# Attention and channel-mix kernel: the order of the work before the first sequence and in the first turn

## What was changed

- The prologue's PE order becomes half of m, transposes of one chunk of x, other half, other chunk; t's high passes run chunk by chunk (high x, then low x), and v's weights are transposed after them. ACT and DVE follow in that order.
- v's bias is loaded as a column into `bias_v`, not as rows transposed on PE with those of q and k; the bias transposition waits for q and k alone.
- ACT sums v's rows after it has shifted k's rows and normalised a tile; `kf` is split later.
- POOL loads the mixing coefficients before the first inverse deviation, and in turn 0 squares relu before the inverse deviation of sequence 2.
- `project_t` waits for relu chunk by chunk; one warm-up product less.

```diff
-    WARM_UP = 9
+    WARM_UP = 8
...
+        bias_v = sb("bias_v", [P, NC])
...
             def project_t(b):
                 pe.wait_ge(x_lo_ready, 2 * b + 2)
-                if b > 0:
-
-                    pe.wait_ge(relu_ready, 2 * b)
                 for d in range(NC):
+                    if b > 0:
+
+                        pe.wait_ge(relu_ready, 2 * b - 1 + d)
...
-                for n in QKV:
+                for n in ("q", "k"):
                     pe.wait_ge(b_loaded[n], 16)
...
-                if c == 0:
-                    last.then_inc(m_ready, 1)
-                    transpose_x(0)
-            last.then_inc(w_ready, 1)
-            pe.wait_ge(w_shifted["v"], 2)
-            transpose_w("v")
-
-            pe.wait_ge(shift_ready, 2)
+                last.then_inc(m_ready if c == 0 else w_ready, 1)
+                pe.wait_ge(xn_ready, 4)
+                transpose_x_chunk(c).then_inc(x0T_ready if c == 0 else xT_ready, 1)
+
+            pe.wait_ge(shift_ready, 1)
...
                 t_pass(c, w_hi, x_hi, c == 0, False)
-            for c in range(NC):
                 pe.wait_ge(x_lo_ready, c + 1)
                 t_pass(c, w_hi, x_lo, False, False)
+            pe.wait_ge(w_shifted["v"], 2)
+            transpose_w("v")
...
             normalise(0, (3,))
-            upper_w("kf")
+            totals("v")
             sc.wait_ge(m_ready, 1)
             nc.scalar.activation(w_hi["m"][:, 0, :], psum[:, M_BANK[0], 0:D], ACT.Copy, scale=W_SCALE["m"]).then_inc(m_hi_ready, 1)
-            upper_x(0)
-            for c in range(NC):
-                upper_x_chunk(0, c)
+            sc.wait_ge(x0T_ready, 1)
+            upper_x_chunk(0, 0)
             sc.wait_ge(w_ready, W_AT["m"])
             nc.scalar.activation(w_hi["m"][:, 1, :], psum[:, M_BANK[1], 0:D], ACT.Copy, scale=W_SCALE["m"]).then_inc(w_hi_ready, 1)
+            sc.wait_ge(xT_ready, 1)
+            upper_x_chunk(0, 1)
+            upper_w("kf")
             upper_w("v")
...
-            for n, b_in in (("q", bq), ("k", bk), ("v", bv)):
+            for n, b_in in (("q", bq), ("k", bk)):
...
+            gp.dma_start(bias_v[:, :], bv.rearrange("(o p) -> p o", p=P), allow_slow_non_contiguous=True).then_inc(b_loaded["v"], 16)
...
-            inverse_deviation(0)
             for n, m_in in (("k", mu_k), ("r", mu_r)):
                 gp.dma_start(mu[n][:, :], m_in.rearrange("(p c) -> p c", c=NC)).then_inc(mu_loaded, 16)
+            inverse_deviation(0)
...
             for b in range(B):
-                if b == 0:
-                    inverse_deviation(2)
                 if 0 < b < B - 1:
                     add_mix(b - 1)
...
                     nc.gpsimd.tensor_tensor(act[:, o, :], relu[:, o, :], relu[:, o, :], ALU.mult).then_inc(act_ready, 1)
+                if b == 0:
+
+                    inverse_deviation(2)
```

More of the change, by code:

```diff
@@ L117, in attention_and_channel_mix_kernel @@
         QKV = {"q": 0, "k": 1, "v": 2}
-        bias_rows = sb("bias_rows", [3 * NC, P])
+        bias_rows = sb("bias_rows", [2 * NC, P])
+        bias_v = sb("bias_v", [P, NC])
         shift = sb("shift", [P, 3, NC])
@@ L124, in attention_and_channel_mix_kernel @@
         scratch = {"q": gate[0][:, 0:2, :], "k": gate[0][:, 2:4, :], "v": relu[:, 0, :].rearrange("p (c o) -> p c o", o=D)}
-        sb("filler_d", [P, 40])
+        sb("filler_d", [P, 38])
         w_hi, w_lo = {}, {}
@@ L172, in attention_and_channel_mix_kernel @@
         xn_ready = sem("xn_ready")
-        xT_ready = sem("xT_ready")
+        xT_ready, x0T_ready = sem("xT_ready"), sem("x0T_ready")
         squares_moved, xT_made = sem("squares_moved"), sem("xT_made")
@@ L201, in attention_and_channel_mix_kernel @@
         W_AT = {n: i + 1 for i, n in enumerate(W_BANK)}
+        W_HI_AT = {"m": 1, "kf": 2, "v": 3, "r": 4, "vf": 5}
         W_LO_AT = {"m": 1, "v": 2, "kf": 3, "r": 4, "vf": 5}
@@ L207, in attention_and_channel_mix_kernel, with biases_of @@
         W_SCALE = {"m": 1.0, "v": 1.0, "kf": 1.0, "r": 1.0, "vf": 0.5}
-        def bias_of(names):
-            at = NC * QKV[names[0]]
-            return psum[:, BIAS_BANK, at:at + NC * len(names)].rearrange("p (n o) -> p n o", o=NC)
+        def biases_of(names):
+            if names == ("v",):
+                return bias_v[:, :]
+            return psum[:, BIAS_BANK, 0:2 * NC].rearrange("p (n o) -> p n o", o=NC)
         def by_chunk(n):
@@ L304, in halves, with transpose_x_chunk @@
                 return hi[:, c, cols], lo[:, c, cols]
+            def transpose_x_chunk(c):
+                for i in range(NT):
+                    last = nc.tensor.transpose(psum[:, XT_BANK[c], i * P:(i + 1) * P],
+                                               features(xn[:, i, :])[:, c], ident[:, :])
+                return last
             def transpose_x(b):
@@ L311, in transpose_x @@
                 for c in range(NC):
-                    for i in range(NT):
-                        last = nc.tensor.transpose(psum[:, XT_BANK[c], i * P:(i + 1) * P],
-                                                   features(xn[:, i, :])[:, c], ident[:, :])
+                    last = transpose_x_chunk(c)
                 last.then_inc(xT_ready, 1)
@@ L350, in transpose_biases @@
             def transpose_biases():
-                for n in QKV:
+                for n in ("q", "k"):
                     pe.wait_ge(b_loaded[n], 16)
-                nc.tensor.transpose(psum[:, BIAS_BANK, 0:3 * NC], bias_rows[:, :], ident[0:3 * NC, 0:3 * NC]).then_inc(bias_ready, 1)
+                nc.tensor.transpose(psum[:, BIAS_BANK, 0:2 * NC], bias_rows[:, :], ident[0:2 * NC, 0:2 * NC]).then_inc(bias_ready, 1)
             pe.wait_ge(warm_zeroed, 1)
@@ L387, in _ @@
                 else:
-                    pe.wait_ge(w_hi_ready, W_AT["m"])
+                    pe.wait_ge(w_hi_ready, W_HI_AT["m"])
                 pe.wait_ge(x_hi_ready, c + 1)
                 t_pass(c, w_hi, x_hi, c == 0, False)
-            for c in range(NC):
                 pe.wait_ge(x_lo_ready, c + 1)
                 t_pass(c, w_hi, x_lo, False, False)
+            pe.wait_ge(w_shifted["v"], 2)
+            transpose_w("v")
             for c in range(NC):
@@ L520, in _, with totals @@
             sc.preload_act_table(ACT.Exp)
-            for n in ("q", "k", "v"):
+            def totals(n):
                 sc.wait_ge(w_loaded[n], 16)
@@ L526, in _ @@
                                          accum_out=row_total[:, QKV[n], o:o + 1]).then_inc(total_ready, 1)
+            totals("q")
+            totals("k")
             def upper_x(b):
@@ L731, in lower_w @@
             def lower_w(n):
-                dv.wait_ge(w_hi_ready, W_AT[n])
+                dv.wait_ge(w_hi_ready, W_HI_AT[n])
                 nc.vector.scalar_tensor_tensor(out=w_lo[n][:, :, :], in0=by_chunk(n), scalar=W_SCALE[n], in1=f32(w_hi[n][:, :, :]),
@@ L738, in prepare @@
                 nc.vector.tensor_scalar(neg_mean_w[:, these, :], row_total[:, these, :], -1.0 / D, None, ALU.mult).then_inc(mean_ready, 1)
-                dv.wait_ge(bias_ready, 1)
+                if names == ("v",):
+                    dv.wait_ge(b_loaded["v"], 16)
+                else:
+                    dv.wait_ge(bias_ready, 1)
                 dv.wait_ge(mean_ready, at)
-                nc.vector.scalar_tensor_tensor(out=shift[:, these, :], in0=bias_of(names), scalar=UNIT,
-                                               in1=neg_mean_w[:, these, :], op0=ALU.mult, op1=ALU.add).then_inc(shift_ready, 1)
+                out = shift[:, these, :] if len(names) > 1 else shift[:, QKV[names[0]], :]
+                mean = neg_mean_w[:, these, :] if len(names) > 1 else neg_mean_w[:, QKV[names[0]], :]
+                nc.vector.scalar_tensor_tensor(out=out, in0=biases_of(names), scalar=UNIT, in1=mean,
+                                               op0=ALU.mult, op1=ALU.add).then_inc(shift_ready, 1)
                 dv.wait_ge(shift_ready, at)
@@ L765, in _ @@
                                            in1=f32(w_hi["m"][:, 0, :]), op0=ALU.mult, op1=ALU.subtract).then_inc(m_lo_ready, 1)
-            for c in range(NC):
-                lower_x(0, c)
+            lower_x(0, 0)
+            dv.wait_ge(w_hi_ready, W_HI_AT["m"])
+            nc.vector.scalar_tensor_tensor(out=w_lo["m"][:, 1, :], in0=psum[:, M_BANK[1], 0:D], scalar=W_SCALE["m"],
+                                           in1=f32(w_hi["m"][:, 1, :]), op0=ALU.mult, op1=ALU.subtract).then_inc(w_lo_ready, 1)
+            lower_x(0, 1)
             dv.wait_ge(mu_loaded, 32)
@@ L770, in _ @@
                 nc.vector.tensor_scalar(mu_left[n][:, :], mu[n][:, :], -1.0, 1.0, ALU.mult, ALU.add).then_inc(mu_left_ready, 1)
-            dv.wait_ge(w_hi_ready, W_AT["m"])
-            nc.vector.scalar_tensor_tensor(out=w_lo["m"][:, 1, :], in0=psum[:, M_BANK[1], 0:D], scalar=W_SCALE["m"],
-                                           in1=f32(w_hi["m"][:, 1, :]), op0=ALU.mult, op1=ALU.subtract).then_inc(w_lo_ready, 1)
```

## The computation

```python
xn = (x - mean(x)) / sqrt(var(x) + 1e-5)
k, q, v = xn @ Wk.T + bk, xn @ Wq.T + bq, xn @ Wv.T + bv
attn = softmax(where(causal, q @ k.T * 256 ** -0.5, -inf)) @ v
x_prev = xn shifted down by one row, zeros first
xr, xk = mu_r * xn + (1 - mu_r) * x_prev, mu_k * xn + (1 - mu_k) * x_prev
ffn = sigmoid(xr @ W_r.T) * (square(relu(xk @ W_k.T)) @ W_v.T)
out = x + attn + ffn
```

## Where the time went without the edit

| What | Value |
|---|---|
| Time, median of 3 (lowest to highest) | 355.47 us (355.41 to 355.92) |
| Profiled execution: time, span | 355.94 us, 354.1 us |
| PE busy | 348.5 us (98%) |
| DVE, ACT, POOL busy | 308.8, 271.1, 212.4 us |
| PE's waits for other engines or DMA | 1.2 us for `act_lo`, 1.2 us for the first memset, 0.3 us for v's bias |
| First half of m starts on PE | 9.71 us |
| First v projection starts on PE | 15.84 us |
| Granted PE clock | 1.00 in all stretches read |

### Profiler output for the unedited kernel

One profiled execution on the slowest core, in us unless ns is written; L12 is line 12 of the kernel. 1 busy time (PEld: TensorE's weight loads), 2 busy tenths in 40 slices (PEclk: granted clock), 3 DMA queues, 4 the chain that ended last, 5 costly groups with the idle time before them and its releaser, 6 DMA issues.

```text
span 354.1 us, 7104 instructions
## 1 busy us (share of the span) xinstructions
PE 348.5 (98%) x2441; PEld 325.0 (92%) x2441; DVE 308.8 (87%) x672; ACT 271.1 (77%) x609; POOL 212.4 (60%) x178
## 2 busy tenths in 40 slices
PE   8999899999999999999999999999999999999996
PEld 6899899999899999989999998999999999999996
DVE  3799998989989899999989999898899989687855
ACT  4889779595977959697795968779597887958650
POOL 5474838295682839558283855828486582747551
PEclk9999999999999999999999999999999999999999
DMA  8606554685774758485565847657673744646003
GB/s 253 191 33 148 177 134 141 191 195 138 149 204 122 188 170 193 121 188 155 156 171 179 186 128 165 182 148 176 180 166 89 158 143 125 174 131 136 0 2 118
DMA packets 130291, 53.15 MB, mean 150 GB/s; under 512 B 108618, under 2 KB 126544, under 8 KB 130256
## 3 DMA queue, kind: packets, MB, share of 16 engines
q1 hardware_dynamic: 129552, 52.18, 56.1%
q10 hardware_dynamic: 544, 0.52, 0.6%
q0 software_dynamic: 160, 0.01, 0.0%
HBM read 27.14 MB, written 25.56 MB: 149 GB/s over the span
## 4 chain that ended last, share of the span: by engine, by line
PE 91%; ACT 4%; DMA 1%; POOL 1%; issue 1%; DVE 1%; DVEq 0%; POOLq 0%
PE psum L298 29%; PE psum L300 29%; PE psum L299 29%; PE psum L418 2%; DMA bias_rows<-in_L_attn_bv 1%; PE psum L380 1%; ACT probs L618 1%; POOL act_lo L950 1%; PE psum L366 1%; ACT prevr L543 1%; POOL bias_rows L880 0%; PE psum L341 0%; PE psum L443 0%; ACT xn L554 0%; POOL act L946 0%
## 5 line engine op out<-in xcount | busy, mean ns | idle before, releaser
L935 POOL TENSOR_TENSOR x_all<-x_all,gate 128x512 f32<-128x512 f32 x30 | 38.7, 1312 | 90.2 <-DVE x_all L813 90.2
L618 ACT ACTIVATE probs<-psum,neg_max 128x512 f32<-128x512 f32 (+1 forms) x64 | 33.5, 526 | 35.4 <-DVE neg_max L793 35.4
L906 POOL TENSOR_TENSOR mixk_lo<-mixk,mixk_hi 128x1024 fp32r<-128x1024 f32 x15 | 36.2, 2414 | 20.9 <-ACT mixk_hi L561 20.9
L298 PE MATMUL psum<-v_hi,pT_hi 128*128 128x256 f32 x160 | 45.6, 285 | 0.0
L299 PE MATMUL psum<-v_lo,pT_hi 128*128 128x256 f32 x160 | 44.3, 277 | 0.0
L300 PE MATMUL psum<-v_hi,pT_lo 128*128 128x256 f32 x160 | 44.2, 276 | 0.0
L950 POOL TENSOR_TENSOR act_lo<-act,act_hi 128x512 fp32r<-128x512 f32 x31 | 39.4, 1293 | 0.0
L906 POOL TENSOR_TENSOR mixr_lo<-mixr,mixr_hi 128x1024 fp32r<-128x1024 f32 x16 | 38.2, 2390 | 1.1 <-ACT mixr_hi L561 1.1
L298 PE MATMUL psum<-w_hi_vf,act_hi 128*128 128x256 f32 x128 | 35.6, 278 | 1.2 <-POOL act_lo L950 1.2
L946 POOL TENSOR_TENSOR act<-relu 128x512 f32<-128x512 f32 x32 | 32.7, 1042 | 5.7 <-ACT relu L625 5.7
L298 PE MATMUL psum<-w_hi_v,x_hi 128*128 128x256 f32 x128 | 35.6, 278 | 0.0
(11 more groups left out here) (129 smaller groups left out, 1258.3 us busy)
## 6 DMA issues: line engine op xcount, KB each, us to landing
prob_rows<-probs SPq DMA_DIRECT2D x15, 640.0 KB, 2.9
raw_w<-prob_rows SPq DMA_DIRECT2D x60, 160.0 KB, 4.2
x_all<-in_L_attn_x SPq DMA_DIRECT2D x15, 512.0 KB, 4.5
out<-x_all SPq DMA_DIRECT2D x15, 512.0 KB, 4.1
xn_rows<-xn SPq DMA_DIRECT2D x14, 512.0 KB, 2.6
raw_qk<-xn_rows SPq DMA_DIRECT2D x56, 128.0 KB, 3.3
x_all<-in_L_attn_x SPq DMA_DIRECT2D x2, 256.0 KB, 4.2
out<-x_all SPq DMA_DIRECT2D x4, 128.0 KB, 1.7
```

What stands on the lines that cost most here:

```text
L298: nc.tensor.matmul(dst, s_hi, m_hi, start=(n == 0), stop=False)
L618: nc.scalar.activation(probs[:, PROB_AT[i]:PROB_AT[i] + (i + 1) * P], score_tile(i, (i + 1) * P), ACT.Exp, bias=neg_max[:, i:i + 1], accum ...
L906: nc.gpsimd.tensor_tensor(lo[:, :, :], whole[:, :, :], f32(hi[:, :, :]), ALU.subtract).then_inc(lo_ready, 1)
L935: nc.gpsimd.tensor_tensor(x_all[:, b % SLOTS, two, :], x_all[:, b % SLOTS, two, :], gate[b % 2][:, two, :], ALU.add).then_inc(y_ready, 1)
```

## Forecast, written ahead of the run

PE was taken to bound the kernel, busy in 98% of the span. 355.47 less 1.18 (wait before the first channel mix) less 0.2 (prologue) gave 354.1 us, range 353.4 to 355.0.

## Timing with the edit

Slower: a run takes 1.1% more time than it did.

The changed kernel takes 359.85 us (median of 4 runs, 359.84 to 360.13) against 355.7 us for the kernel before (355.41 to 355.96) on the same chip: ratio 1.0113, 95% interval 1.01 to 1.0127. It is slower by 4.15 us. The profiled execution has a span of 358.1 us.

A forecast was written before the change was run, and what follows sets the result against it.

The forecast's parts named there:

- The step that failed: End of the kernel: with PE full after the first channel mix, nearly all of the 1.18 us saved should reach the end.
- The gain from POOL's order: First turn: squares ahead of the inverse deviation on POOL remove PE's whole 1.18 us wait before the first channel mix.
- That the wait repeats in no later turn: Turns after the first: PE's 1.18 us gap before the first channel mix repeats in none of them.
- The prologue: Before the first turn: new order counted as 0.2 us gained, between a loss of 0.2 and a gain of 0.7.
- The likely reason: Prologue: v's transposes come late, ACT splits v's weights; PE keeps only about 0.25 us head start unless ACT's stream moves.
- The first half of m: Prologue: without the waits for v's bias and v's sums, product m could start about 1 us sooner.
- The rival that was given: v's bias column lands 3 us late, DVE holds back m's and x's low halves: about 356.4 us; slower by over 0.2%: 0.07.

## Review

### Why the prediction was wrong

The prediction was 354.1 us, with 353.4 to 355.0 us as its range; the change took 359.85 us against 355.7 us.

- **The main cause was not in the sum at all.** The change adds a small buffer for v's bias and takes 8 bytes off a filler to pay for it. Since buffers are placed in steps of 32 bytes (inferred, and in line with every run), the filler took as much room as ever and the new buffer took 32 bytes, so all the split weights moved by 32 bytes against the data with which PE multiplies them. In every turn four of the five stages that read them then took longer (channel mix 2.84 instead of 2.72 us, gates 2.83 instead of 2.75, keys 2.80 instead of 2.74, v 2.84 instead of 2.78). The kernel before with that shift alone took 360.76 us against 355.62 us; the whole change with the weights put back took 355.32 us. Why the pace depends on the places stays open.
- **The step that failed** is "since PE is full afterwards, nearly all of it should reach the end". It took PE's pace in all later turns as given. PE was indeed full, and that is why a pace 1.6% slower (0.33 us on a turn of about 20.8 us) came straight to the end: 4.92 us over 15 turns, five times the gain. The edited filler and the new buffer stood in the full diff and got no term.
- **The gain from POOL's order was right.** The forecast was that squares ahead of the deviation end the wait of 1.18 us before the first channel mix. That wait is gone, and this part alone made the kernel before 0.94 us faster (354.68 us). It was a little over-sized: some 0.4 us of the lead are lost in the second turn. With the squares first, PE comes to that turn's channel mix some 0.2 us before POOL's low half is there, and the channel mix behind that stop takes 2.93 instead of 2.72 us. That the wait repeats in no later turn was read from the kernel before, where PE came later; it didn't hold for the kernel that the forecast was about.
- **The prologue had the wrong sign.** It was put at a gain of 0.2 us, between a loss of 0.2 and a gain of 0.7. With the weights in place it costs 0.64 us (355.32 against 354.68 us). The likely reason had been named: v's weights are transposed and split late, and ACT's stream follows. No run puts that one step back, so which part of the prologue costs is not shown. With the new prologue and the weights in place, DVE waited 1.79 us for their high half, PE 0.5 us for their low half and 0.3 us for the first exponential, which came 1.05 us later. The prediction took this as a gain that gets lost, when it was a loss. The first half of m did start 0.99 us sooner (8.72 against 9.71 us), as forecast.
- **The rival that was given did not happen.** v's bias as a column of single elements was to land late and bring about 356.4 us, a figure without a working. Its use at 10.25 us had waited for v's row sums (0.66 us), and no wait for that load is shown. The time did end on the slower side, but for another reason.

The moved weights alone cost 5.14 us, the squares first alone gained 0.94, and the new prologue cost 0.64: together 4.84 us, and 4.15 us were measured. In the changed kernel PE, being slower, comes to the second turn's channel mix at 57.17 us, after the low halves (56.94), so the 0.4 us that are lost there with the squares first at the old pace aren't lost. That would account for most of the difference; the rest is not settled.

### What to carry to other kernels

Before a diff's waits are summed, look at what it does to the places of buffers: a declared buffer, however small, moves all that stands behind it, and bytes taken off a filler pay for it only if the rounding of both is counted. When PE is full and the time changes with no new wait, compare the pitch of the same matmuls in the same stage, by their starts; here 0.33 us in each turn outweighed a wait of 1.18 us in one. To separate it from the order of work, put the addresses back and leave the order, then move the addresses alone.

### What the runs showed of the hardware that was not expected

In the steady turns, the pace of four of PE's stages depends on where the weights stand relative to the other buffers, not on where they stand alone. With the weights 32 bytes later or 32 bytes earlier than in the kernel before, the time was 360.76 and 360.75 us; with the weights at the later addresses and nearly all other buffers moved by as much, 355.56 us.

No one distance between the two operands of a product is the good one. A stationary slice is 512 bytes wide in a partition here, so distances are given modulo 512, counted from the declarations with each buffer rounded up to 32 bytes. From act_hi to the weights of the channel mix they are 192 in the kernels that kept the pace, 224 and 160 in those that lost it; gates and v have the same three. The keys' two operands are 256 apart where their pace was kept, and 32 bytes more or less where it was lost. But t's operands are 256 apart as well, and t took 2.79 us there, 2.80 us with its weights moved, and 2.75 us when its operands stayed and only the weights of v, r and vf moved.

Nor do the places of the kernel before always give the faster pace. In the first turn of the kernel before, behind the stop of 1.18 us, the channel mix runs through at the slower one, at a granted clock of 1.00:

```profile
37.17 0.28 PE L299 MATMUL psum<-w_lo_vf,act_hi 128*128 128x256 f32 x1
...
39.76 0.28 PE L300 MATMUL psum<-w_hi_vf,act_lo 128*128 128x256 f32 x1
```

These are 22 steps in 2.59 us, 118 ns each, as with the weights moved (2.84 us for 24), where the later turns of the same kernel need 113 ns (2.72 us for 24). What decides between the two paces was not tried.

The Trainium skill (SBUF — State Buffer, Who interferes with whom) gives PE two read ports, one for the moving operand and one for the weight load, independent of each other, and says that PE waits for no one. By that alone the places of the operands would not matter; here 24 matmuls took 2.84 instead of 2.72 us when the weights' places alone changed, with no wait for another engine shown. That the two reads get into each other's way would fit, but no run shows it, nor excludes that other engines' accesses take part.
